# Attention and FFN block: z of two early tiles on ScalarE, other PSUM banks, another load order, Wq split in pieces

### Which function is being tuned?

```
x: 2 x 2048 x 512, ctx: 2 x 77 x 384, float32 throughout, 16 heads of 32
z = layernorm(x)
q = z @ Wq + bq;  k = ctx @ Wk + bk;  v = ctx @ Wv + bv
a = softmax(clip(q k^T / sqrt(32), -10000, 10000))      per head
y = x + (a v) @ Wo + bo
out = y + gelu(layernorm(y) @ U1 @ V1 + b1) @ U2 @ V2 + b2      rank 128, 2048 wide
```

### What was edited?

It acts in the first blocks alone. z of blocks 2 and 3 (the third and fourth) is made by ScalarE as rstd * x + z_shift, for which GpSimd makes z_shift = -mean * rstd; VectorE no longer makes these. The second half of Q of block 0 goes to bank 7 and does not wait for the copy of the first. The banks for the turned z of blocks 2 and 3 are 6 and 7, then 7 and 4, with waits to match. Wo is loaded ahead of Wv. The first half of Wq is split into high and low parts in two pieces of two row groups each, and TensorE waits for each piece apart. A few operations of VectorE, ScalarE and GpSimd change places in the order of the start.

```diff
-        z_bank = lambda j, b, u: B6 if u == 0 else B7 if is_block(2, j, b) or is_block(3, j, b) else B4
+        def z_bank(j, b, u):
+            if is_block(2, j, b):
+                return (B6, B7)[u]
+            if is_block(3, j, b):
+                return (B7, B4)[u]
+            return (B6, B4)[u]
+
+        q_bank = lambda j, b, half: B7 if is_block(0, j, b) and half else B4
...
+        QROWS = (slice(0, KD // 2), slice(KD // 2, KD))
...
             load_x(0, 1)
+            sp.dma_start(wo_f, wo).then_inc(in_wo, 16)
             sp.dma_start(wv_f, wv).then_inc(in_wv, 16)
-            sp.dma_start(wo_f, wo).then_inc(in_wo, 16)
...
+            def shift_of(j, b):
+
+                n = 2 * j + b
+                pool.wait_ge(rstd_done, n + 1)
+                for k in (2 * b, 2 * b + 1):
+                    pool.tensor_scalar(z_shift[:, k:k + 1], mv[:, k, 0:1], rstd[:, k:k + 1], -1.0,
+                                       ALU.mult, ALU.mult).then_inc(shift_done, 1)
...
                 for b in range(2):
-                    if is_block(0, j, b):
-                        rstd_of(1, 0)
                     if is_block(1, j, b):
                         rstd_of(1, 1)
+                        shift_of(1, 1)
                     if there(NA, j, b, -1):
                         normalise(*shift(j, b, -1), 1)
                     if there(NA, j, b, 0):
                         subtract_max(j, b, 0)
+                    if is_block(0, j, b):
+                        rstd_of(1, 0)
+                        shift_of(1, 0)
...
+            def norm_z(j, b):
+                n = 2 * j + b
+                for u in range(2):
+                    k = 2 * b + u
+                    act.wait_ge(shift_done, 2 * (n - 2) + u + 1)
+                    act.wait_ge(zt_full, 2 * n + u - 1)
+                    act.activation(z[:, u, :], xa[:, k, :], ACT.Identity, bias=z_shift[:, k:k + 1],
+                                   scale=rstd[:, k:k + 1]).then_inc(z_done, 1)
...
                 exponent(0, 0, 0)
+                norm_z(1, 0)
                 q_copy(0, 1, 0)
                 exponent(0, 0, 1)
                 q_copy(0, 1, 1)
                 turned_z(1, 0)
                 copy_probs(0, 0, 0, (0, 1))
+                norm_z(1, 1)
                 q_copy(1, 0, 0)
                 copy_probs(0, 0, 0, (2,))
+                exponent(0, 1, 0)
                 copy_probs(0, 0, 1, (0, 1))
-                exponent(0, 1, 0)
...
-            dve.wait_ge(wq_hi, 1)
-            dve.tensor_tensor(wq_half(wq_r[:, 1, :, :], 0), wq_f[0],
-                              wq_half(wq_r[:, 0, :, :], 0).bitcast(F32), ALU.subtract).then_inc(wq_lo, 1)
+            for i, rows in enumerate(QROWS):
+                dve.wait_ge(wq_hi, i + 1)
+                dve.tensor_tensor(wq_half(wq_r[:, 1, rows, :], 0), wq_f[0][:, rows, :],
+                                  wq_half(wq_r[:, 0, rows, :], 0).bitcast(F32), ALU.subtract).then_inc(wq_lo, 1)
...
                 turned_z(0, 1)
+                clip(0, 0, 1)
+                maxima(0, 0, 1)
                 dve.wait_ge(in_bv, 16)
                 v_sum(0)
-                clip(0, 0, 1)
-                maxima(0, 0, 1)
-                norm_z(1, 0)
                 sums(0, 0, 0)
                 v_sum(1)
                 norm_stats(1, 1, 0)
                 norm_stats(1, 1, 1)
+                sums(0, 0, 1)
                 turned_z(1, 0)
-                sums(0, 0, 1)
                 clip(0, 1, 0)
                 maxima(0, 1, 0)
-                norm_z(1, 1)
                 clip(0, 1, 1)
                 maxima(0, 1, 1)
                 sums(0, 1, 0)
                 norm_stats(2, 0, 0)
                 turned_z(1, 1)
+                norm_stats(2, 0, 1)
                 heads_low(0, 0)
                 sums(0, 1, 1)
-                norm_stats(2, 0, 1)
...
-                    if u == 0:
-                        if isinstance(j, int) and n < 3:
-                            until(pe, zt_lo, 2 * n - 1)
-                        else:
-                            pe.wait_ge(pt_copied, 6 * n - 13)
+                    if is_block(1, j, b):
+                        pe.wait_ge((zt_lo, q_done)[u], 1)
                     elif is_block(2, j, b):
-                        pe.wait_ge(v_copied, 2)
+                        pe.wait_ge((zt_lo, v_copied)[u], (3, 2)[u])
                     elif is_block(3, j, b):
-                        pe.wait_ge(zt_lo, 2 * n)
+                        pe.wait_ge((zt_lo, q_done)[u], 6)
+                    elif u == 0:
+                        until(pe, pt_copied, 6 * n - 13)
...
-                if half:
+                if half and n:
                     pe.wait_ge(q_done, 2 * n + 1)
-                elif is_block(2, j, b) or is_block(3, j, b):
+                elif is_block(2, j, b):
                     pe.wait_ge(q_done, 2 * n)
                 for i in range(2):
                     g = 2 * half + i
                     for k in range(KD):
-                        last = product(B4[:, i * TA:(i + 1) * TA],
+                        if n == half == i == 0 and k % 2 == 0:
+                            pe.wait_ge(wq_lo, k // 2 + 1)
+                        last = product(q_bank(j, b, half)[:, i * TA:(i + 1) * TA],
...
-            pe.wait_ge(wq_lo, 1)
             project_q(0, 0, 0)
```

More of the change, by code:

```diff
@@ L151, in xattn_ffn @@
         rstd = sb("rstd", [P, 4])
+        z_shift = sb("z_shift", [P, 4])
         smax = sb("smax", [P, 4, H])
@@ L179, in xattn_ffn @@
             sem(n) for n in ("wq_hi", "wq_lo", "wq_lo_pool", "wo_hi", "wo_lo"))
-        stats_done, mv_done, var_done, rstd_done, z_done = (
-            sem(n) for n in ("stats_done", "mv_done", "var_done", "rstd_done", "z_done"))
+        stats_done, mv_done, var_done, rstd_done, shift_done, z_done = (
+            sem(n) for n in ("stats_done", "mv_done", "var_done", "rstd_done", "shift_done", "z_done"))
         zt_full, zt_hi, zt_lo, q_full, q_done = (
@@ L364, in rstd_of @@
                                    ALU.pow).then_inc(rstd_done, 1)
+            def shift_of(j, b):
[4 more added lines that the diff above has]
+                                       ALU.mult, ALU.mult).then_inc(shift_done, 1)
             rstd_of(0, 0)
-            pool.wait_ge(wq_hi, 2)
+            pool.wait_ge(wq_hi, 3)
             pool.tensor_tensor(wq_half(wq_r[:, 1, :, :], 1), wq_f[1],
@@ L480, in q_copy @@
                     g = 2 * half + i
-                    last = act.activation(qt[:, b, g, :], B4[:, i * TA:(i + 1) * TA], ACT.Identity,
+                    last = act.activation(qt[:, b, g, :], q_bank(j, b, half)[:, i * TA:(i + 1) * TA], ACT.Identity,
                                           bias=bq_c[:, g:g + 1])
                 last.then_inc(q_done, 1)
-            turned_z(0, 0)
-            for half in range(2):
-                act.wait_ge(in_wq[half], 16)
-                act.activation(wq_half(wq_r[:, 0, :, :], half), wq_f[half], ACT.Copy).then_inc(wq_hi, 1)
+            def norm_z(j, b):
[6 more added lines that the diff above has]
+                                   scale=rstd[:, k:k + 1]).then_inc(z_done, 1)
+            turned_z(0, 0)
+            act.wait_ge(in_wq[0], 16)
+            for rows in QROWS:
+                act.activation(wq_half(wq_r[:, 0, rows, :], 0), wq_f[0][:, rows, :], ACT.Copy).then_inc(wq_hi, 1)
+            act.wait_ge(in_wq[1], 16)
+            act.activation(wq_half(wq_r[:, 0, :, :], 1), wq_f[1], ACT.Copy).then_inc(wq_hi, 1)
             act.dma_start(bias_row[:, :], bv.partition_broadcast(P)).then_inc(in_bv, 16)
@@ L661, in norm_z @@
                 dve.wait_ge(rstd_done, n + 1)
+                if is_block(4, j, b):
+                    dve.wait_ge(z_done, 2 * n)
                 for u in range(2):
```

### What did one profiled run look like?

One profiled execution on the slowest core, in us unless ns is written; L12 is line 12 of the kernel. 1 busy time (PEld: TensorE's weight loads), 2 busy tenths in 40 slices (PEclk: granted clock), 3 DMA queues, 4 the chain that ended last, 5 costly groups with the idle time before them and its releaser, 6 DMA issues.

```text
span 581.2 us, 11992 instructions
## 1 busy us (share of the span) xinstructions
PE 557.4 (96%) x4804; PEld 464.9 (80%) x4804; DVE 486.9 (84%) x700; ACT 306.6 (53%) x505; POOL 366.7 (63%) x282
## 2 busy tenths in 40 slices
PE   8897999999999999999988997999999999999996
PEld 7686887889888988889876775888888888888884
DVE  5697889899888998899679987897979797978675
ACT  3444444454444444454455545766666666666662
POOL 2665957676767767776657555666565656565561
PEclk9997999999999999999989999999999999999999
DMA  8422072313231232202411423012121212101012
GB/s 320 149 77 75 20 290 93 101 36 103 92 110 59 70 112 92 99 37 67 143 59 54 131 62 135 1 56 90 55 91 56 90 55 90 56 19 55 18 57 88
DMA packets 25262, 50.35 MB, mean 87 GB/s; under 512 B 2936, under 2 KB 3064, under 8 KB 24824
## 3 DMA queue, kind: packets, MB, share of 16 engines
q1 hardware_dynamic: 24920, 49.07, 24.4%
q10 hardware_dynamic: 288, 0.52, 0.3%
HBM read 32.49 MB, written 16.78 MB: 85 GB/s over the span
## 4 chain that ended last, share of the span: by engine, by line
PE 79%; DVE 9%; DMA 4%; POOL 2%; ACT 2%; issue 2%; SPq 1%; POOLq 0%; DVEq 0%; ACTq 0%
PE bank L931 47%; PE ps_s L931 14%; PE bank L1005 5%; PE ps_s L979 5%; PE bank L1021 5%; PE bank L1046 2%; PE bank L953 2%; DMA ss<-in_wq 1%; DMA xs<-in_x 1%; DVE ss L712 1%; DVE ssum L726 1%; DVE z L665 1%; DVE smax L721 1%; DMA fw<-y_between 1%; POOL ss L381 1%
## 5 line engine op out<-in xcount | busy, mean ns | idle before, releaser
L451 POOL TENSOR_TENSOR hs_r<-ss,hs_r 128x512 fp32r<-128x512 f32 x63 | 90.8, 1441 | 89.4 <-ACT hs_r L634 88.9
L613 ACT ACTIVATE ss<-ps_s,once 128x512 f32<-128x512 f32 x128 | 88.1, 690 | 67.8 <-PE ps_s L931 64.4
L931 PE MATMUL ps_s<-p1t_r,v_r 128*128 128x512 f32 x384 | 112.2, 401 | 0.3 <-DVE p1t_r L777 0.3
L931 PE MATMUL bank<-hs_r,u_r 128*128 128x512 f32 x384 | 109.2, 393 | 0.7 <-DVE hs_r L788 0.7
L381 POOL TENSOR_TENSOR ss<-ss,smax 128x1232 f32<-128x1232 f32 x32 | 75.5, 2360 | 47.0 <-DVE smax L721 47.0
L931 PE MATMUL bank<-zt_r,wqo_r 128*128 128x256 f32 x768 | 98.9, 284 | 1.7 <-ACT qt L481 1.1
L931 PE MATMUL bank<-wqo_r,ot_r 128*128 128x512 f32 x384 | 99.1, 407 | 0.7 <-DVE ot_r L734 0.5
L931 PEld LDWEIGHTS bank<-zt_r,wqo_r 128*128 128x128 f32 x768 | 92.5, 188 | 3.8 <-issue 1.8
L931 PEld LDWEIGHTS bank<-hs_r,u_r 128*128 128x128 f32 x384 | 72.0, 188 | 17.9 <-DVE hs_r L788 1.2
L389 POOL TENSOR_TENSOR ss<-ss,rsum 128x1024 f32<-128x1024 f32 x32 | 61.6, 1924 | 37.0 <-DVE rsum L728 36.9
L931 PEld LDWEIGHTS bank<-wqo_r,ot_r 128*128 128x128 f32 x384 | 71.0, 191 | 16.7 <-DVE ot_r L734 0.9
(11 more groups left out here) (83 smaller groups left out, 820.9 us busy)
## 6 DMA issues: line engine op xcount, KB each, us to landing
xs<-in_x SPq DMA_DIRECT2D x64, 256.0 KB, 3.1
y_between<-xs SPq DMA_DIRECT2D x32, 256.0 KB, 2.0
xs<-y_between SPq DMA_DIRECT2D x4, 1024.0 KB, 5.8
fw<-y_between SPq DMA_DIRECT2D x4, 1024.0 KB, 5.5
out<-xs SPq DMA_DIRECT2D x16, 256.0 KB, 2.0
out<-fw SPq DMA_DIRECT2D x16, 256.0 KB, 2.0
ss<-in_wq SPq DMA_DIRECT2D x2, 512.0 KB, 7.7
xs<-in_Wo SPq DMA_DIRECT2D x1, 1024.0 KB, 11.2
```

Of the source, the lines that this page charges most:

```text
L451: pool.tensor_tensor(hs[:, c % 4, 1, :], hg[:, c % 4, :], hs[:, c % 4, 0, :].bitcast(F32), ALU.subtract)\
L613: act.activation(hg[:, c % 4, :], ps_s[:, c % 4, :], ACT.Gelu_apprx_tanh, bias=b1_c[:, c:c + 1]).then_inc(h_gelu, 1)
L931: mm = pe.matmul(ps, lhs(a), rhs(c), start=first and i == 0, stop=last and i == len(PASSES) - 1)
```

### How long did it take before?

| | |
|---|---|
| time, median of three | 585.09 us |
| the profiled execution | 583.29 us |
| its span | 581.2 us |
| TensorE busy | 557.4 us, 96% |
| VectorE busy | 486.9 us, 84% |
| GpSimd busy | 366.7 us, 63% |
| ScalarE busy | 306.6 us, 53% |
| mean granted TensorE clock | 0.991 |
| TensorE's share of the chain that ended last | 79% |

### What did the forecast say?

With VectorE no longer the limit, TensorE's own work was taken to bound the start. Gains of 1.1 us (Q's second half), 2.5 us (idle) and 1.9 us (clock) sum to 5.5: 585.1 - 5.5 = 579.6 us, range 577.5 to 582.8.

### What happened to the run time?

The edit saved 1.1% of the run time.

The kernel after takes 577.7 us (577.34 to 577.94), the kernel before, beside it, 584.86 us (584.27 to 587.48). The ratio is 0.9887 with a 95% interval from 0.9859 to 0.9916.

The account below looks back on a forecast made before the run.

Parts of the forecast that it names:

- The place: First 56 us alone: TensorE idles 3.67 us until block 3's low z is made, starting the weighed values at 50.93 us.
- The second half of Q: Block 0's Q on TensorE: the wait of 1.09 us between its halves goes, counted as 1.1 us gained.
- Wo does come early enough for ScalarE's copy of the second half: Block 0's Q: ScalarE can copy the second half early because Wo lands earlier; part of the 1.1 us.
- The idle time: TensorE ahead of block 0's weighed values: some 2.5 of 3.67 us idle goes; the last z split stays behind the turn.
- VectorE is no longer the limit: Before the weighed values VectorE's work shrinks by more than TensorE's idle, leaving TensorE's own work as the limit.
- The clock: Block 0's weighed values and scores lose 2.4 us at 1.2 GHz after the idle time; 1.9 us counted as coming back.
- VectorE loses 5.86 us: VectorE's chain before the weighed values: two pairs of z operations, 2.93 us each, go to ScalarE.
- Behind this TensorE has no long wait, so the gain lasts: After block 0's weighed values TensorE has no long wait, so its gain should last to the kernel's end.
- ScalarE as the danger: ScalarE's added 2.4 us delays TensorE by 3.67 us at low clock: 587.7 us; chance of over 0.5% slower 0.03.

### Why was the prediction right, and where its reasons were not?

The prediction was 579.6 us with a range of 577.5 to 582.8 us, and the kernel takes 577.7 us (before: 584.86). The direction and the size were right. Of its steps:

- **The place: right.** It said that the gain arises ahead of and at the weighed values of block 0, where TensorE stood idle for 3.67 us and then ran at the low clock. The two traces differ by 5.87 us in the stretch from block 0's Q to the Q projection that follows the scores of block 2 (44.01 us to 38.14), and by 5.7 us in the whole span.
- **The second half of Q: right in kind.** It counted 1.1 us for the wait between the halves. With both halves in one bank again, and nothing else changed, the weighed values start 1.15 us later, and the kernel takes 0.991 of before in place of 0.9887 (two chips, intervals overlap). Ahead of that, at the first scores, 1.84 us were won, counted from Q of block 0: a second wait for ScalarE's copies of Q, 0.58 us, went with the first, and the prediction did not count it. Wo does come early enough for ScalarE's copy of the second half, as the prediction has it: its split on ScalarE ends at 18.12 us (19.57 before), and the copy starts at 18.32 us. VectorE, which now waited for the x of block 2 until 19.59 us (18.49 before), gave part of it back: TensorE waits 1.13 us for it at 25.36 us in place of 0.44.
- **The idle time: right, slightly short.** It counted 2.5 us of 3.67. TensorE now waits 0.36 us for ScalarE's copy of Q and 0.86 us for VectorE, so 2.45 us are gone. That VectorE is no longer the limit, and TensorE's own work is all that is left, is not quite so: besides the 0.86 us there are the 1.13 us at 25.36 us, and the chain that ended last begins, in the kernel after, with the load of block 2's x until 19.57 us.
- **The clock: right in kind, undersized.** It counted 1.9 us. The weighed values fell from 3.67 to 1.96 us and the scores from 1.87 to 1.13: 2.45 us, the most there was. Filling the idle time with transposes that nobody reads gave the same 2.4 us in that place with nothing else changed, which ties the low clock to the idle time. But that kernel took 583.32 us against 583.81, a ratio of 1.0002 (0.9972 to 1.0033). Half of the 2.4 us was lost again at a load, and the kernel before does not always have the low clock there: in 6 of 25 runs on one chip its mean granted clock was 0.997, too high for the 7 us at half the clock that the profiled execution shows, and these runs took 582.1 us in the median, 583.81 being that of all. So 1.9 us is too little for the profiled execution, and for the median about 1.8 us is what all its low clocks beyond that mean cost (an estimate, 583.81 less 582.1). Compared with the kernel before at that same mean, the kernel with z on ScalarE alone took 579.9 us (three runs) and the one with z moved to where GpSimd is idle 579.5 us (five runs), 2.1 and 2.6 us less. This is near the 1.92 and 2.34 us by which their weighed values start earlier. How much of the whole change's gain in the median is the clock's stays open. The Trainium skill says in "TensorE: Matmul & The Clock Gate", Part 1, that the gate follows how busy TensorE has lately been; the granted clocks between 50 and 55 us, 0.50 before and 1.00 after, agree.
- **"VectorE loses 5.86 us" by giving away two pairs of z: the step that failed.** It read 2.93 us a pair as work. The work is 1.0 us a pair, and the rest was a stand behind a subtraction on GpSimd that ran at the same time. VectorE's busy time fell by 4.1 us and not by 5.86, as the pair of block 4 came to stand so in its turn. With the pairs kept on VectorE, in the kernel before, and moved by one or two operations to where GpSimd stands idle, each took 0.99 us and the kernel 580.58 us (0.9941). With the pairs on ScalarE and nothing else changed it was 580.77 us (0.9949). With all other parts of the change and z on VectorE, at places where each pair took 0.99 us, it was 578.79 us (0.9896), the same as the whole change within its interval, and from VectorE's first operation on block 2's x to the weighed values it took 27.90 us against 27.86. (Only one of these two places is free of GpSimd. In the other it was GpSimd's subtraction that took longer, 3.54 us against 2.25, which delayed nothing that counts here.) So ScalarE was one way to be rid of the stand, and its help was not needed.
- **"Behind this TensorE has no long wait, so the gain lasts": the outcome right, the reason wrong.** TensorE does wait again for VectorE, 1.11 us before block 2's weighed values in the kernel before and 1.30 us in the kernel after. VectorE stands there behind the load of block 6's x (from 79.37 us, 85.09 before), which follows the first block's y store. The gain lasted because that y came 5.9 us earlier, and the load behind it took about as long as before (13.20 us from block 1's weighed values to x, 13.01 before); in four of the kernels tried it took about 1 us more.
- **ScalarE as the danger: it did not come.** The prediction's way to a slower kernel was that the work added to it, 2.4 us by its estimate, delays TensorE by a whole idle time. Its two pairs take 1.52 us each, 3.04 us, and the one new wait behind it is 0.36 us.

**The main cause, then:** VectorE's chain ahead of the weighed values of block 0 no longer stands behind GpSimd for some 1.9 us in each of two pairs of z (2.93 against 0.99 us), and starts earlier by the second bank for Q (1.15 us at the weighed values). Of the 3.9 us of standing some 2.3 us reach the weighed values: 2.34 us with the pairs only moved on VectorE, and 2.28 us are left of the whole change's 3.43 with Q in one bank. TensorE's idle time so falls from 3.67 to 1.22 us and the clock stays at 2.4 GHz behind it, which by the traces gives 2.45 us more there. What the reordering of single operations, the load order and the two pieces of Wq are worth alone was not tried; Q of block 0 starts 0.05 us earlier, at 12.26 us.

### What carries over to other kernels?

Before moving an operation off a busy engine, compare its length in the critical place with the same operation elsewhere in the trace, and look at what GpSimd does in that time: if its end clings to the end of a GpSimd operation, moving it by one place in the order may win what a move to another engine would. Count a gain at the start only as far as the wait that hands it on, here a load that stands behind a store in the queue. And where TensorE idles ahead of a dense stretch, reckon a possible low clock into the price of the idle time, but not as a sure one.

### What did the runs show of the hardware?

- A pair of `tensor_scalar` operations on 128x512 floats in SBUF took 0.99 us on VectorE alone and 2.93 us when it started 0.16 or 0.17 us ahead of a GpSimd subtraction. When it started 0.44 or 0.43 us behind the start of one, it took 0.99 us and the subtraction 3.53 or 3.54 us in place of 2.25. The loss can fall on either side.
- VectorE stands so in nearly every block: 13 of its 16 pairs of z take 2.93 us in the kernel before, and 12 of 14 in the kernel after. Between 100 and 290 us TensorE waits for nothing in either trace, so there it costs no time. The stall is worth mending only where TensorE waits.
- The clock fell behind idle times of 3.67, 3.24, 2.96, 2.34, 2.32 and, near 300 us, 1.59 us, and at the same places in other executions it did not: behind 3.20 us at 348.79 us in the kernel after, behind 3.38 us at 351.37 us with z on ScalarE alone, and behind 1.59 us in the run with the filled idle time. Each of the eight traces has one low stretch of about 3.5 us near 300 or 350 us, and three have another before 100 us. The kernel before scattered from 581.67 to 589.48 us in 25 runs on one chip, and the time goes with the mean granted clock: 581.67 to 583.65 us in the six runs at 0.997, 586.0 to 589.48 us in the four at 0.988 or less.
- The start is not fixed either: Q of block 0 began between 11.02 and 12.52 us in the eight traces, and kernels are better compared from there on.
